# A graph attention and expert kernel: x's root, normalised rows and first projections moved among the edge counts of the prologue

## What was changed

ScalarE: the root is taken after 12 counts in place of 20, and the copies of the first two pairs' transposes stand behind counts 17 and 19. VectorE: the reciprocal of the root and the normalising of 16 blocks stand ahead of the wait for all counts; before, 4 blocks stood behind it and 16 behind the positions. TensorE: the two small products stand behind the second pair's projection in place of ahead of the first transposes. No instruction is added or removed in the program's text.

```diff
--- before.py
+++ after.py
@@ -604,16 +604,17 @@
                     last = pe.transpose(soft[:, m * P:(m + 1) * P], rows_of_tiles, ident[:, :])
                 last.then_inc(lay_T, 1)
 
-            pe.wait_ge(start_ready, 1)
-            pe.matmul(bank[7][:, 0:NB], shift[:, :], start[:, 0:NB], start=True, stop=False)
-            pe.matmul(bank[7][:, 0:NB], corner[:, :], start[:, 1:NB + 1], start=False, stop=True)\
-              .then_inc(next_done, 1)
             transposes(0)
             pe.wait_ge(wext_ready, 1)
             for i in range(NB // 2):
                 if i + 1 < NB // 2:
                     transposes(i + 1)
                 project(i)
+                if i == 1:
+                    pe.wait_ge(start_ready, 1)
+                    pe.matmul(bank[7][:, 0:NB], shift[:, :], start[:, 0:NB], start=True, stop=False)
+                    pe.matmul(bank[7][:, 0:NB], corner[:, :], start[:, 1:NB + 1], start=False, stop=True)\
+                      .then_inc(next_done, 1)
                 if i in LAYOUT_AT:
                     layout_T(LAYOUT_AT.index(i))
                 if i == LAYOUT_AT[0]:
@@ -782,9 +783,17 @@
                                ACT.Copy).then_inc(xT_copied, 1)
 
             act.wait_ge(half_ready, 1)
-            for b in range(NB):
+            for b in range(12):
                 count(b)
             x_root(0)
+            for b in range(12, 17):
+                count(b)
+            turned(0)
+            for b in range(17, 19):
+                count(b)
+            turned(1)
+            for b in range(19, NB):
+                count(b)
 
             def layout_copies(n):
                 act.wait_ge(lay_T, n + 1)
@@ -799,9 +808,8 @@
                     act.activation(srcP[:, 2 * P:width], soft[:, 0:width - 2 * P], ACT.Copy)\
                        .then_inc(lay_copied, 1)
 
-            turned(0)
             for i in range(NB // 2):
-                if i + 1 < NB // 2:
+                if 1 < i + 1 < NB // 2:
                     turned(i + 1)
                 act.wait_ge(h_done, i + 1)
                 two = psum[:, 2 + 2 * (i % 2):4 + 2 * (i % 2), :]
@@ -1050,15 +1058,15 @@
                     w_ext[:, k, HF:wide], w_tmp.rearrange("p s (h o) -> p (s h) o", h=H), AX.X, ALU.add))
             v.nop().then_inc(wext_ready, 1)
 
+            v.wait_ge(std_ready, 1)
+            c.link(v.reciprocal(rstd[:, :], rstd[:, :]))
+            x_normal(0, 16)
             v.wait_ge(counted, NB)
             c.link(v.memset(start[:, NB:NB + 1], float(E)))
             c.link(v.tensor_scalar(start[:, 0:NB], start[:, 0:NB], 0.5, 0.5 * RL, ALU.mult, ALU.add))
             c.link(v.scalar_tensor_tensor(start[:, 0:NB], qn[:, :], float(RL), start[:, 0:NB],
                                           ALU.mult, ALU.add))
             v.nop().then_inc(start_ready, 1)
-            v.wait_ge(std_ready, 1)
-            c.link(v.reciprocal(rstd[:, :], rstd[:, :]))
-            x_normal(0, 4)
 
             v.wait_ge(next_done, 1)
             c.link(v.tensor_tensor(sm1[:, :], bank[7][:, 0:NB], start[:, 0:NB], ALU.is_equal))
@@ -1068,7 +1076,7 @@
                                           ALU.add, ALU.subtract))
             c.link(v.tensor_tensor(sm1[:, :], sm1[:, :], sm2[:, :], ALU.mult))
             v.tensor_tensor(spos[:, :], sm1[:, :], start[:, 0:NB], ALU.add).then_inc(spos_ready, 1)
-            x_normal(4, NB)
+            x_normal(16, NB)
 
 
             v.wait_ge(lay_in, 16 * TG)
```

## The computation

```python
def gnn(x, edge_src, edge_dst, W, a_src, a_dst):        # N 2500, F 256, H 4, F_OUT 64
    h = einsum('nf,hfo->nho', x, W)
    e_s = einsum('nho,ho->nh', h, a_src)
    e_d = einsum('nho,ho->nh', h, a_dst)
    scores = leaky_relu(e_s[edge_src] + e_d[edge_dst], 0.2)
    m = segment_max(scores, edge_dst)
    ex = exp(scores - m[edge_dst])
    alpha = ex / maximum(segment_sum(ex, edge_dst)[edge_dst], 1e-9)
    return relu(segment_sum(alpha[:, :, None] * h[edge_src], edge_dst)).reshape(N, 256)

def ffn(x, gamma, beta, Wr, br, W1, b1, W2, b2):        # 8 experts, top 2, hidden 512
    xn = layernorm(x) * gamma + beta
    w = softmax of the two largest of xn @ Wr + br, zero for the other experts
    return sum over e of w[:, e] * (gelu(xn @ W1[e] + b1[e]) @ W2[e] + b2[e])

x = x + gnn(layernorm(x), src, dst, W, a_src, a_dst)
x = x + ffn(x, ...)
```

## The kernel as it stood

| what | us |
|---|---|
| median of three timed runs (lowest, highest) | 1252.16 (1251.83, 1253.8) |
| the profiled execution: span from its first to its last instruction; no other time of it is listed | 1249.1 |
| busy GpSimd / VectorE / TensorE / ScalarE | 784.9 / 726.1 / 661.5 / 419.7 |
| 664 gathers of GpSimd (L529): busy / idle ahead of them | 630.8 / 204.6 |
| of that idle time, "issue" | 201.9 |
| 20 gathers of destination rows (L501): busy | 18.9 |
| 20 scatters into `ed_tab` (L516): busy / idle ahead of them | 19.8 / 12.9 |
| 80 matmuls of the projection (L592): busy | 20.3 |

### Its profile

One profiled execution on the slowest core, in us unless ns is written; L12 is line 12 of the kernel. 1 busy time (PEld: TensorE's weight loads), 2 busy tenths in 40 slices (PEclk: granted clock), 3 DMA queues, 4 the chain that ended last, 5 costly groups with the idle time before them and its releaser, 6 DMA issues.

```text
span 1249.1 us, 11021 instructions
## 1 busy us (share of the span) xinstructions
PE 661.5 (53%) x2666; PEld 524.6 (42%) x2666; DVE 726.1 (58%) x1781; ACT 419.7 (34%) x1058; POOL 784.9 (63%) x835
## 2 busy tenths in 40 slices
PE   0630343455335643465435643365447579999990
PEld 0520232244223432344324432244336558888880
DVE  6611476558665775558655775558677853333325
ACT  3550243144323443144423443144421532222210
POOL 5577777777777777777777777777710025555540
PEclk9975657787678766777677776776777579999995
DMA  8564434344444434444344444443491212222217
GB/s 281 177 119 108 110 106 109 109 111 110 107 110 110 110 107 108 109 111 110 107 111 110 111 107 109 109 111 106 118 357 44 84 34 69 76 72 72 68 59 254
DMA packets 79451, 143.95 MB, mean 115 GB/s; under 512 B 22337, under 2 KB 50467, under 8 KB 79267
## 3 DMA queue, kind: packets, MB, share of 16 engines
q0 software_dynamic: 39664, 110.31, 31.9%
q1 hardware_dynamic: 37147, 30.44, 8.0%
q10 hardware_dynamic: 2584, 2.56, 0.6%
HBM read 126.48 MB, written 17.40 MB: 115 GB/s over the span
## 4 chain that ended last, share of the span: by engine, by line
POOL 50%; PE 19%; issue 18%; DVE 6%; DMA 2%; PEld 1%; ACT 1%; PEldq 1%; DVEq 0%; POOLq 0%
POOL ring L529 49%; PE psum L731 7%; PE psum L745 7%; PE psum L592 1%; POOL ring L501 1%; PEld psum L641 1%; PEldq L643 1%; PE psum L719 1%; PE psum L683 1%; DVE acc L1479 1%; DVE acc L1480 1%; ACT ring L882 1%; PE psum L674 1%; DMA ring<-in_dst,ring 1%; DMA h_tab<-ring 1%
## 5 line engine op out<-in xcount | busy, mean ns | idle before, releaser
L529 POOL DMA_INDIRECT ring<-h_tab,srcP x664 | 630.8, 950 | 204.6 <-issue 201.9
L641 PE MATMUL psum<-ring,shared 128*128 128x260 f32 x1328 | 387.0, 448 | 450.5 <-DVE acc L1118 391.9
L641 PEld LDWEIGHTS psum<-ring,shared 128*128 128x128 f32 x1328 | 284.1, 222 | 540.2 <-DVE acc L1118 407.4
L826 ACT ACTIVATE shared<-iota_f,Dcol 128x128 f32<-128x128 f32 x664 | 202.0, 386 | 29.6 <-PEq L643 29.5
L1205 DVE TENSOR_TENSOR ring<-ring,psum 128x2048 f32<-128x2048 f32 x83 | 189.8, 2287 | 2.8
L844 ACT ACTIVATE Ex<-Z 128x128 f32<-128x128 f32 x21 | 6.5, 309 | 516.8 <-DVE Z L1172 516.8
L1118 DVE TENSOR_TENSOR acc<-acc,psum 128x260 f32 x332 | 140.0, 422 | 59.7 <-PEq L643 24.2
L1140 DVE STREAM_TRANSPOSE TB<-ring 128x128 f32<-128x128 f32 x21 | 8.5, 403 | 226.4 <-DMA ring<-h_tab,srcP 226.3
L540 POOL DMA_INDIRECT ring<-z_tab,ring x54 | 52.5, 972 | 116.4 <-DVEq L1418 100.3
L549 POOL DMA_INDIRECT ys_tab<-shared,ring x54 | 53.9, 998 | 85.5 <-DVE shared L1438 77.2
L928 ACT ACTIVATE RS_all<-psum,tail_consts 128x256 f32<-128x256 f32 x108 | 45.2, 470 | 158.0 <-PE psum L731 158.0
(11 more groups left out here) (293 smaller groups left out, 620.5 us busy)
## 6 DMA issues: line engine op xcount, KB each, us to landing
ring<-h_tab,srcP POOLq DMA_INDIRECT x664, 2.8
ring<-in_L_ffn_W SPq DMA_DIRECT2D x16, 512.0 KB, 11.0
h_tab<-ring SPq DMA_DIRECT2D x10, 260.0 KB, 2.6
ring<-in_x SPq DMA_DIRECT2D x1, 2432.0 KB
z_tab<-ring SPq DMA_DIRECT2D x2, 1024.0 KB, 4.4
ring<-ys_tab SPq DMA_DIRECT2D x4, 512.0 KB, 9.0
ring<-ys_tab ACTq DMA_DIRECT2D x4, 512.0 KB, 9.6
out<-acc SPq DMA_DIRECT2D x4, 512.0 KB
```

Source lines behind the costliest of these rows:

```text
L529: pool.indirect_dma_start(out=ring[:, t % RING, :], out_offset=None, in_=h_tab, in_offset=bass.IndirectOffsetOnAxis(ap=srcP[:, t:t + 1], a ...
L641: pe.matmul(sums[G_at % NSUM][:, 0:MW], dst_oh[:, n % OHB, 2 * g + r, :], ring[:, t % RING, :], start=(r == 0), stop=(r == 1))
L826: last = act.activation(dst_oh[:, n % OHB, k, :], iota_f[:, :], ACT.Square, scale=-1.0, bias=Dcol[:, t:t + 1])
```

## Timing with the edit

New time over old: 0.9957, so close to no change.

The changed kernel takes 1246.49 us (median of four runs, 1246.15 to 1246.99); the kernel before, run beside it, 1252.72 us (1251.83 to 1253.8). The ratio is 0.9957, 95% interval 0.9945 to 0.9969: faster by 0.3 to 0.55%. The span of the profiled execution falls from 1249.1 to 1244.6 us.

The account below looks back on a forecast made before the run. The bound was taken to be when GpSimd can start its 664 gathers, where projections' stores and scatters meet. Starting near 73.3 instead of 78.6 us takes 5.3 us off 1252.16, giving 1246.9 us, range 1244.8 to 1249.4.

Parts of the forecast that it names:

- whatever moves the gathers' start moves the end by as much: GpSimd's 664 gathers, 78.6 to 910.4 us: only the first waits for data, so an earlier start shortens the kernel equally.
- a gain needs both chains, scatters and stores, to move: Before GpSimd's gathers: scatters ended at 75.96 us, the last table store issued at 71.37 took 6.47; both must move.
- the later projections would lose about 1 us to the products: TensorE's later projections: about 1 us lost to the two small products, so the last store is issued some 5 us earlier.
- the forecast 73.3: Start of GpSimd's gathers: near 73.3 us instead of 78.6, with scatters ending near 73.0 and the last store landing near 72.8.
- the two chains would end close together: Ahead of the gathers: scatters end near 73.0 us and the last store lands near 72.8.
- Sign may need its table again: ScalarE's counts after the early root: Sign may need another table load, 1.28 us; the last count ends under 1 us later.
- The strongest way to slower: ScalarE's switches each reload tables (1.28 us), copies wait: counts end near 49, scatters start near 53, gathers near 81; about 1254.7 us.
- the first e-values come right behind the last count, about 6 us earlier: Prologue's first projection: last count ends near 43 us, first e-values right behind it, about 6 us before the former 49.35.

## Afterwards

### Why the prediction was right, and where its steps were off

The prediction was 1246.9 us, from 1244.8 to 1249.4, faster with a chance of 0.89; measured were 1246.49 us, and 1245.44 us when the change ran a second time.

**The main cause.** The kernel's end hangs on when GpSimd can start its 664 gathers, and that waits for the later of two chains: the projections' results stored in `h_tab`, and the 20 scatters into `ed_tab`. Before, TensorE's program had two small products, which need all 20 edge counts, ahead of the first transposes, and x's root stood behind the counts on ScalarE; so transposes began at 44.73 us. In the new order they begin at 37.88, the first e-values come at 43.06 in place of 49.35, and the first gather starts at 72.72 in place of 78.60 us. No work was saved; 5.9 us of idle time was taken from the front of a queue of gathers that wait for nothing else the trace can name.

**It takes all engines' orders at once.** With the root and the rows early but TensorE's two small products still first, the e-values came at 49.19 us and the kernel gained 1.3 us (ratio 0.999, interval 0.9981 to 1.0). With the products late but root and rows behind the counts, it lost 1.0 us (ratio 1.001, interval 1.0001 to 1.002). With both, but the first two copies left behind the counts on ScalarE, it gained 3.2 us (0.9975). The whole gained 6.2 and 6.1 us by the medians (5.4 and 6.0 by the ratios). So the parts do not add: an engine that keeps the old order holds back the others.

**That whatever moves the gathers' start moves the end by as much: held.** Four kernels on one chip, all of them parts or variants of the change, started the gathers at 72.67, 76.42, 77.35 and 79.18 us and took 1244.64, 1247.54, 1249.47 and 1251.75 us: 7.1 us of time for 6.5 us of start. The points are not exact: from the first to the second, 3.75 us of start gave 2.9 us of time. In the profile of that second kernel the stretch from the last gather's start to the end took 336.9 us, in the other six profiles 338 to 339. The first profile of the change seemed to speak against it, since its last gather started only 4.0 us sooner: a gather took 949 ns there, 946 before. In a second profile of the change it took 946 again. Within one execution such a difference of 0.2% over 830 us of gathers is 1.9 us, a third of the effect that was looked for.

**That a gain needs both chains, scatters and stores, to move: held, with sizes a little off.** The scatters were forecast to start 2.9 us earlier, near 47.4, and to end near 73.0. They started 3.4 us earlier, at 46.95 in place of 50.34 us, because it is now the positions that release them (46.66) and not the e-values, and they ended at 72.42. The last store was forecast some 5 us earlier, near 66.4, because the later projections would lose about 1 us to the products, and its landing near 72.8. They lost 0.4 us: the e-values came 6.3 us sooner and the last store was issued 5.9 us sooner, at 65.48. Its landing events end at 71.93, 6.45 us later, so the 6.47 us carried over from before was right. The gathers thus started 0.6 us sooner than the forecast 73.3. That the two chains would end close together was forecast too: the stores alone would have allowed 72.70 us, by the 0.77 us between the last landing event and the first gather in the kernel before, and the scatters 72.72, by the 0.30 us between two gathers. When the change ran again, the scatters came last by 0.3 us. With the products yet one pair sooner the scatters ended at 71.04 us and the gathers still started at 72.67, for then the stores came last.

**That Sign may need its table again: it did not.** The load ahead of the root began at 32.86 us and took 1.28 us, the root ran at 34.16 and the next Sign began at 34.28, with no load between; the copies at 39.03 and 41.15 needed none either. So one load serves all three functions. The strongest way to slower, several loads and copies that hold up the counts until 49 us, had no ground: the last count ended at 42.54, 0.5 us later than before. Nor does its sum come out: scatters from 53 us would have ended near 78.6, by the 25.6 us that they took before, which puts the gathers near 78.9, not 81, and the time near 1252.5; no row stands behind the 81. The Trainium skill, "ScalarE: Activation LUTs", section "Table sets: the hidden batching unit", says that functions are loaded in sets and that cheap ones such as copy are in every set; these rows agree for Copy, and show it for Sign beside Sqrt. The Trainium skill, "ScalarE: Activation LUTs", section "What ACT_TABLE_LOAD costs", states 1283 ns for the load, as measured here, and 2.66 us in all with a drain; from the end of the twelfth count (32.66 + 0.19 = 32.85) to the start of the root the trace shows 1.31 us, so the measurement decides for the shorter one here.

**That the first e-values come right behind the last count, about 6 us earlier: the time was right, the path in part luck.** They came at 43.06 us, 6.3 us earlier, but they do not wait for that count (42.54). VectorE was done with the weights at 36.64 us, not 35.6, so normalised rows came from 37.09 and not from about 36; and the first pair's projection took 3.34 us and not the 2.79 of before, for which the forecast had no term. The late rows cost nothing, as the first copy stands behind the 17th count: when the change ran again, rows came from 36.17 us, yet the copy at 39.06 in place of 39.03 and the e-values at 43.36. A small misreading: in the kernel before, the twelfth count ended at 32.65 + 0.19 = 32.84 us, not 32.74, for the reading of its sum belongs to it.

### What to carry to other kernels

An engine works its program in order, so one wait for late data holds up everything behind it, also what needs none of it (in the kernel before, TensorE stood 29.1 us ahead of the small products, with the transposes behind them): look for the first long wait of each engine and ask what behind it could go ahead. A reordering has to be done on all engines that the chain crosses, and a half of it can cost time. When two chains meet, work out both ends: the gain is what the later one allows, and once they end together, shortening one alone gains nothing. A chain of waits shows a transfer only up to the point where the chain leaves it (71.15 us for the last store here, whose landing events go on to 71.93), so its landing has to be read from the transfer's own events.

### What the runs showed of the hardware

The first pair's projection, eight matmuls of 128 x 264 in fp32, took 2.79 us in the kernel before and 3.34 and 3.63 us in the two profiles of the change. It took 3.68 us with the small products still ahead of the transposes, 3.17 with the products late and all else as before, 3.89 with the products one pair sooner, and 3.88 with the first copies behind all counts. Later pairs took 1.95. The line of the projection's matmuls in two stretches (duration of one in ns, smallest, median and largest; first and last start in us), at first the first pair with the copies behind all counts:

```profile
L592 PE MATMUL psum<-ring x8: 644/644/806, 42.7 to 45.9; 128*128 128x264 f32 x8
```

Then the second pair of the changed kernel:

```profile
L592 PE MATMUL psum<-ring x8: 386/386/388, 43.3 to 44.9; 128*128 128x264 f32 x8
```

The eight starts spread over 3.2 us in the one and 1.6 us in the other. A factor of two is also what lies between the two levels of TensorE's clock, 1.2 and 2.4 GHz. The profile's windows give the granted clock as 1.00, the level of 2.4 GHz, from 36 to 48 us of the changed kernel, but for the start of that stretch this is no measurement: the trace's records of the clock begin only at 42.3 us there, and at 46.8 us with the copies behind all counts, both with 1.00. In all seven traces the quick pace sets in around the first such record, at 42.3 to 48.8 us. TensorE had been idle for 23.95 us before the transposes of the changed kernel, and with the copies behind all counts for another 4.18 us ahead of the projection, all of which was slow.

So the pace points to the lower level of the clock up to that record, which no record shows and no run tried apart from the order. It moves the e-values of a prologue by up to 1.1 us between one order and another, as much as a part of this change is worth.
